# A two-layer decoder kernel: ScalarE subtracts the last four heads' maxima in most tiles of cross attention, and the matmuls for the value rows move to a later place

## The edit

In layer 0 and in tiles 3 to 7 of layer 1, DVE subtracts the maxima of 12 heads instead of 16. For the other four heads ACT reads the scores from PSUM and takes the exponential with the negated maximum as its bias, in four instructions of 128x77. The scale 1/sqrt(8) moves from the exponential into the queries. PE waits for both engines (`probs_ready` and `high`) before it overwrites the scores. The matmuls of the value rows leave the levels: those of sequence 0 stand before the first query of layer 0, those of sequence 1 before the scores of tile 3, in the place of 14 warm matmuls; ACT's copies and POOL's masked products move with them. In layer 1 the warm matmuls stand before the first scores, parts of the attention change places, and the queries of the second sequence are made earlier. The key masks move from tile 3 of layer 0 to the mixture of experts.

```diff
+HV = H - GH
+
+
+def parted(l, i):
+
+    return l == 0 or i >= 3
+
+
+def partings(g):
+
+    return sum(parted(n // NT, n % NT) for n in range(g))
+
+
...
-VREP_AT = (((3, 0), (3, 2 * P), (1, 0)), ((0, 0), (0, 2 * P), (3, 0)))
+VREP_AT = (((3, 0), (1, 0), (2, 0)), ((6, 0), (6, 2 * P), (7, 0)))
...
-A_BANK = ((5, 6, 5, 6, 5, 6, 5), (5, 6, 4, 5, 6, 4, 6))
+A_BANK = ((5, 6, 5, 6, 5, 6, 5), (5, 6, 7, 5, 6, 4, 6))
...
-FILL_GLA = (5, 2, 5, 4, 7)
+FILL_GLA = (5, 4)
...
             def values(l, b):
 
-                pool.wait_ge(s.vr_kept, b + 1)
+                pool.wait_ge(s.vr_kept, NJ * (b + 1))
                 m = wk("summask") if l == 0 else rowm1[:, b, :, :].rearrange("p m f -> p (m f)")
                 pool.tensor_tensor(
                     vblk[:, l, b, :, :].rearrange("p j (g f) -> p j g f", g=NG // 2),
                     vrep_sb[:, b, :, l * D:(l + 1) * D].rearrange("p j (g f) -> p j g f", g=NG // 2),
                     m.rearrange("p (j one f) -> p j one f", j=NJ, one=1).broadcast_to([P, NJ, NG // 2, 2 * GF]), ALU.mult).then_inc(s.vb_ready, 1)
 
-            for b in range(B):
-                key_blocks(0, b)
-            for b in range(B):
-                values(0, b)
-            for b in range(B):
-                key_blocks(1, b)
+            for l in range(2):
+                for b in range(B):
+                    key_blocks(l, b)
+            values(0, 0)
...
             pool.dma_start(whi[:, :, :], ffn0.rearrange("p (e m i) -> p e (m i)", e=E0, m=3)[:, :, 0:2 * I0]).then_inc(s.w_hi, 16)
             add_bias(0, 0)
+            values(0, 1)
             add_bias(0, 1)
-            pool.wait_ge(s.rowm, 1 + B)
-            for b in range(B):
-                values(1, b)
...
+            pool.wait_ge(s.rowm, 1 + B)
+            for b in range(B):
+                values(1, b)
...
-            for b in range(B):
-                act.wait_ge(s.vrep, b + 1)
-                for j, (k, at) in enumerate(VREP_AT[b]):
-                    last = act.copy(vrep_sb[:, b, j, :], bank[k][:, at:at + 2 * D])
-                last.then_inc(s.vr_kept, 1)
+            def value_rows(b, js):
+
+                for j in js:
+                    k, at = VREP_AT[b][j]
+                    act.wait_ge(s.vrep, NJ * b + max(i for i in range(NJ) if VREP_AT[b][i][0] == k) + 1)
+                    act.copy(vrep_sb[:, b, j, :], bank[k][:, at:at + 2 * D]).then_inc(s.vr_kept, 1)
+
+            for l in range(2):
+                last = act.mul(bqs[:, l:l + 1], wk(f"bq{l}"), XSCALE)
+            last.then_inc(s.bq_scaled, 1)
...
             def query0(u):
 
                 act.wait_ge(s.q_mm, u + 1)
+                if u == 0:
+                    act.wait_ge(s.bq_scaled, 1)
                 act.activation(qT[:, u // 2, (u % 2) * 2 * P:(u % 2 + 1) * 2 * P], bank[7 if u else 0][:, 0:2 * P], ACT.Identity,
-                               bias=wk("bq0")).then_inc(s.xq_ready, 1)
+                               bias=bqs[:, 0:1], scale=XSCALE).then_inc(s.xq_ready, 1)
...
             def query1(b):
                 act.wait_ge(s.q_mm, queries(1, b) + 1)
                 act.wait_ge(s.score, TPB * (b + 1))
-                act.activation(qT[:, b, :], bank[7 if b else 5][:, :], ACT.Identity, bias=wk("bq1")).then_inc(s.xq_ready, 1)
+                act.activation(qT[:, b, :], bank[7 if b else 5][:, :], ACT.Identity, bias=bqs[:, 1:2], scale=XSCALE).then_inc(s.xq_ready, 1)
...
@@ -572,7 +592,19 @@
 
                 g = l * NT + i
                 act.wait_ge(s.probs_ready, g + 1)
-                act.activation(probs[:, g % 2, :], probs[:, g % 2, :], ACT.Exp, scale=XSCALE).then_inc(s.exp_ready, 1)
+                n = (HV if parted(l, i) else H) * KEYS
+                act.activation(probs[:, g % 2, 0:n], probs[:, g % 2, 0:n], ACT.Exp).then_inc(s.exp_ready, 1)
+
+            def last_heads(l, i):
+
+                g = l * NT + i
+                act.wait_ge(s.rmax, g + 1)
+                if g >= 2:
+                    act.wait_ge(s.pT, NJ * (g - 1))
+                for h in range(GH):
+                    last = act.activation(probs[:, g % 2, (HV + h) * KEYS:(HV + h + 1) * KEYS], bank[NG - 1][:, h * KEYS:(h + 1) * KEYS],
+                                          ACT.Exp, bias=rowmax[:, g % 2, HV + h:HV + h + 1])
+                last.then_inc(s.high, 1)
...
                         turned_probs(l, i - 1, 0)
+                        if i < NT and parted(l, i):
+                            last_heads(l, i)
                         turned_probs(l, i - 1, 1)
...
+                    if (l, i) == (0, 2):
+                        value_rows(1, (0, 1, 2))
                     if i < NT:
+                        if (l, i) == (0, 0):
+                            last_heads(l, i)
                         probs_exp(l, i)
...
             ln_rstd(LN_X0, 0)
+            value_rows(0, (0, 1))
             ln_out(LN_X0, 0)
             ln_rstd(LN_X0E, 0)
+            value_rows(0, (2,))
             query0(0)
...
                 if lv == 3:
 
-                    dve.wait_ge(s.bo_mm, 1)
-                    bo = work_sb[:, WORK["bo0"][0]:WORK["bo0"][0] + 2 * D]
-                    dve.tensor_tensor(bo, bo, bank[2][:, 0:2 * D], ALU.add).then_inc(s.bo_ready, 1)
+                    dve.wait_ge(s.w_mm, 1)
                     dve.tensor_tensor(woutc[:, :], wln[:, :], bank[2][:, 2 * D:3 * D], ALU.add).then_inc(s.w_c, 1)
 
+            dve.wait_ge(s.bo_mm, 1)
+            bo = work_sb[:, WORK["bo0"][0]:WORK["bo0"][0] + 2 * D]
+            dve.tensor_tensor(bo, bo, bank[3][:, 0:2 * D], ALU.add).then_inc(s.bo_ready, 1)
...
-                        dve.tensor_reduce(mx, sc, AX.X, ALU.max).then_inc(s.rmax, 1)
+                        dve.tensor_reduce(mx, sc, AX.X, ALU.max, negate=True).then_inc(s.rmax, 1)
                         if (l, i) == (1, 1):
                             attention(1, 1)
                         if (l, i) == (1, 2):
                             attention(1, 2)
+                        if (l, i) == (1, 3):
+                            ln_norm(LN_X1, 1, X)
                         dve.wait_ge(s.rmax, g + 1)
                         if g >= 2:
                             dve.wait_ge(s.pT, NJ * (g - 1))
+                        m = NG - 1 if parted(l, i) else NG
                         dve.tensor_tensor(
-                            probs[:, g % 2, :].rearrange("p (m h k) -> p m h k", m=NG, h=GH), sc,
-                            mx.rearrange("p m (h one) -> p m h one", one=1).broadcast_to([P, NG, GH, KEYS]),
-                            ALU.subtract).then_inc(s.probs_ready, 1)
+                            probs[:, g % 2, 0:m * GK].rearrange("p (m h k) -> p m h k", m=m, h=GH), sc[:, 0:m],
+                            mx[:, 0:m].rearrange("p m (h one) -> p m h one", one=1).broadcast_to([P, m, GH, KEYS]),
+                            ALU.add).then_inc(s.probs_ready, 1)
...
-                        if i == 3:
-                            key_masks()
...
-                        if i == 0:
+                        if i == 1:
                             attention(1, 0)
                         if i == 2:
                             attention(1, 3)
                             dve.wait_ge(s.x_att, B)
-                            ln(LN_X1, 1, X)
+                            ln_moments(LN_X1, 1, X)
...
+                if i == 3:
+                    key_masks()
...
                 if lv == 3:
 
                     pe.wait_ge(s.kT_ready, 1)
-                    for l in range(2):
-                        mm(bank[2][:, l * D:(l + 1) * D], wk(f"bv{l}").broadcast_to([P, P]), wk(f"wo{l}"))
                     pe.wait_ge(s.minus, 1)
                     pe.wait_ge(s.w_ln, 1)
-                    last = mm(bank[2][:, 2 * D:3 * D], minus[:, :], wln[:, :])
-                    last.then_inc(s.bo_mm, 1)
-                if 1 <= lv <= 2:
-
-                    b = lv - 1
-                    pe.wait_ge(s.v_ready, B)
-                    pe.wait_ge(s.k_ready, B)
-                    pe.wait_ge(s.q_ready, B)
-                    if b:
-                        pe.wait_ge(s.vr_kept, b)
-                    wv = work_sb[:, WORK["wv0"][0]:WORK["wv0"][0] + 2 * D]
-                    for j, (k, at) in enumerate(VREP_AT[b]):
-                        o = bank[k][:, at:at + 2 * D]
-                        if j < 2:
-                            for odd in range(2):
-                                w0 = (j * P + odd * REST) % KEYS
-                                last = mm(o.rearrange("p (n two f) -> p n two f", two=2, f=GF)[:, :, odd, :], both[:, b, w0:w0 + P],
-                                          wv.rearrange("p (n two f) -> p n two f", two=2, f=GF)[:, :, odd, :])
-                        else:
-                            w0 = j * P % KEYS
-                            last = mm(o, both[:, b, w0:w0 + P], wv)
+                    mm(bank[2][:, 2 * D:3 * D], minus[:, :], wln[:, :]).then_inc(s.w_mm, 1)
+
+            def value_rows(b, js):
+
```

(69 more changed lines are left out.)

## The program it belongs to

```python
x = x + L0_attn(layernorm(x))                  # gated linear attention
x = x + L0_xattn(ctx, ctx, layernorm(x), mask) # 16 heads of 8 channels, 77 keys
x = x + L0_ffn(layernorm(x))                   # 8 experts, 2 chosen
x = x + L1_attn(layernorm(x))                  # one head, softmax over all scores
x = x + L1_xattn(layernorm(x), ctx, ctx, mask1)
x = x + L1_ffn(layernorm(x))                   # 8 experts with a capacity

# a cross attention, both layers:
q = heads(query @ Wq + bq) / sqrt(8);  k = heads(key @ Wk + bk);  v = heads(value @ Wv + bv)
scores = where(mask, -1e18, q @ k.T)
out = merge(softmax(scores) @ v) @ Wo + bo
```

## Where the time went without the edit

| | us |
|---|---|
| median of 3 runs | 286.35 (286.31 to 286.75) |
| the profiled execution | 286.91 |
| its span | 285.1 |

### Its profile

One profiled execution on the slowest core, in us unless ns is written; L12 is line 12 of the kernel. 1 busy time (PEld: TensorE's weight loads), 2 busy tenths in 40 slices (PEclk: granted clock), 3 DMA queues, 4 the chain that ended last, 5 costly groups with the idle time before them and its releaser, 6 DMA issues.

```text
span 285.1 us, 5532 instructions
## 1 busy us (share of the span) xinstructions
PE 262.4 (92%) x2111; PEld 204.0 (72%) x2116; DVE 180.8 (63%) x511; ACT 139.1 (49%) x273; POOL 59.9 (21%) x76
## 2 busy tenths in 40 slices
PE   7899989889999999999999999698889898989994
PEld 2589986646656797888878888366455565889983
DVE  5457769998684656666654638867867759833322
ACT  2643515757775563253643474256677733344210
POOL 1635792015911001000000000101100014290000
PEclk9999999999999999999999999999999999999999
DMA  6890008100000000000000002910000000000002
GB/s 200 312 375 14 1 2 253 46 0 2 2 1 2 0 2 0 2 1 0 0 2 0 3 0 74 442 76 0 2 0 2 2 0 3 0 1 2 0 2 74
DMA packets 4106, 13.57 MB, mean 48 GB/s; under 512 B 240, under 2 KB 2304, under 8 KB 3696
## 3 DMA queue, kind: packets, MB, share of 16 engines
q1 hardware_dynamic: 2832, 10.48, 9.9%
q0 software_dynamic: 1248, 2.73, 3.2%
HBM read 12.69 MB, written 0.52 MB: 46 GB/s over the span
## 4 chain that ended last, share of the span: by engine, by line
PE 70%; DVE 13%; ACT 6%; issue 5%; DMA 2%; POOL 2%; POOLq 0%; SPq 0%; DVEq 0%; ACTq 0%
PE banks L1181 62%; PE banks L1439 4%; DVE rowmax L1032 3%; DVE region_c L1040 3%; PE banks L1199 2%; DMA early_sb<-in_early 2%; PE banks L1686 2%; POOL region_c L432 1%; DVE disp L976 1%; DVE stats L733 1%; ACT L657 1%; DVE X L1112 1%; ACT nT L458 1%; POOL region_a L361 1%; DVE amax L990 1%
## 5 line engine op out<-in xcount | busy, mean ns | idle before, releaser
L1181 PE MATMUL banks<-region_a 128*128 128x128 f32 (+3 forms) x316 | 41.4, 281 | 1.0 <-DVE region_a L1166 0.5
L1181 PEld LDWEIGHTS banks<-region_a 128*128 128x128 f32 x316 | 38.7, 191 | 3.3 <-issue 1.2
L657 ACT ACTIVATE region_a<-banks 128x512 f32<-128x512 f32 x32 | 19.0, 598 | 40.8 <-PE banks L1181 40.7
L1094 DVE TENSOR_TENSOR region_a<-banks,region_a 128x512 f32<-128x512 f32 x32 | 22.0, 688 | 22.9 <-ACT region_a L657 22.6
L1181 PEld LDWEIGHTS banks<-region_b,region_a 128*128 128x128 f32 x256 | 30.9, 192 | 1.9 <-issue 0.5
L1181 PE MATMUL banks<-region_b,region_a 128*128 128x128 f32 x256 | 31.3, 275 | 0.0
L1439 PE MATMUL banks<-early_sb,region_c 128*128 128x128 f32 (+1 forms) x160 | 24.8, 282 | 4.6 <-ACT region_c L575 1.7
L1181 PE MATMUL banks<-xhi,whi 128*128 128x512 f32 x64 | 27.5, 430 | 0.4 <-DVE region_a L1094 0.2
L1032 DVE TENSOR_REDUCE rowmax<-banks 128x16 f32<-128x1232 f32 x16 | 22.9, 1434 | 6.8 <-PE banks L1181 6.8
L1439 PEld LDWEIGHTS banks<-early_sb,region_c 128*128 128x128 f32 (+1 forms) x160 | 16.8, 138 | 12.6 <-issue 3.2
L1181 PE MATMUL banks<-xlo,whi 128*128 128x512 f32 x64 | 25.3, 395 | 0.0
(11 more groups left out here) (180 smaller groups left out, 445.8 us busy)
## 6 DMA issues: line engine op xcount, KB each, us to landing
region_e<-in_ffn SPq DMA_DIRECT2D x1, 4096.0 KB, 13.4
region_b<-in_ffn SPq DMA_DIRECT2D x1, 3072.0 KB, 11.4
whi<-in_ffn POOLq DMA_DIRECT2D x1, 2048.0 KB, 8.7
work_sb<-in_work SPq DMA_DIRECT2D x1, 1305.0 KB, 8.7
X<-in_x SPq DMA_DIRECT2D x2, 256.0 KB, 3.1
out<-X SPq DMA_DIRECT2D x2, 256.0 KB, 2.4
early_sb<-in_early SPq DMA_DIRECT2D x1, 448.5 KB, 5.8
padmask_sb<-in_padmask POOLq DMA_DIRECT2D x1, 384.0 KB, 3.8
```

Of the source, the lines that this page charges most:

```text
L657: act.activation(gact[:, u % 2, :], bank[2 * (u % 2)][:, :], ACT.Silu).then_inc(s.act, 1)
L1094: dve.tensor_tensor(hid[:, i % 2, c, :], bank[2 * (u % 2) + 1][:, :], gact[:, u % 2, :], ALU.mult).then_inc(s.hid, 1)
L1181: return pe.matmul(o, lhsT=l, rhs=r, start=start, stop=stop, **kw)
```

## Measured

Faster: a run takes 1.3% less time than it did.

The changed kernel has two times. Four executions took 282.76, 282.89, 290.39 and 291.39 us, with a mean granted clock of PE of 0.998, 1.000, 0.964 and 0.959; beside them the kernel before took 286.49 us (286.31 to 286.75). The ratio to before is 0.987 (0.985 to 0.990) for the executions at full clock alone; the other two were 3.9 and 4.9 us slower than before. Over all ten executions that this study has of the changed kernel, six had the lower clock (289.80 to 291.39 us) and four the full one (282.59 to 282.89 us). The mean of all ten is 287.3 us, so the change as it stands is no gain. The profiled execution has the lower clock, and so has every trace of this kernel here.

A forecast was written before the change was run, and what follows sets the result against it. It took PE to bound the levels, and the loop of scores, maxima and subtraction to limit layer 0's first cross-attention tiles. 2.1 - 0.6 + 1.0 + 1.0 = 3.5 us gave 282.9 us, with 290.3 us on the other side.

The forecast's parts named there:

- the way to the other side: Cross attention: small exponentials run behind ACT's copies, scores wait, 13 tiles lose 0.5 us each: 290.3 us; no chance given.
- Levels: In the levels, two value-row blocks of 1.54 us leave PE; 2.1 of the 3.1 us counted as gain.
- the late levels' pace: In the levels without value rows, handing over between PE, DVE and POOL leads, at 2.13 us a level.
- The value rows' return: Before layer 0's first queries, ACT's copies of the returned matmuls stand in the way: 0.6 us back.
- The split of the maxima: Cross attention: 0.36 us a tile in four tiles of layer 0 and two of layer 1, halved to 1.0 us.
- the half: Cross attention: the 2.1 us counted over six tiles cut to 1.0 us, PE nearly full and ACT in order later.
- Layer 1: In layer 1, earlier queries and warm matmuls before the first scores hide waits: 1.0 us together.
- the earlier queries: In layer 1, queries made earlier hide 0.70 us of ACT.
- warm matmuls that fill a wait: In layer 1, warm matmuls before the first scores hide a similar wait; 1.0 us together with the earlier queries.

The follow-up runs named there:

- a second kernel with the same filling: The changed kernel with value-row matmuls put back into the levels, and layer 1's cross attention beginning as before the change: 285.02 us, ratio to before 0.992.

## Review

### Why the prediction was right at full clock, and what it left out

The prediction was 282.9 us, with 282.6 to 282.9 measured in the executions at full clock. It left out that the change makes PE's clock fall in other executions, which then take 290 to 291 us, more than the 286.5 us before. The prediction had named 290.3 us too, as the way to the other side in which ACT's small exponentials hold up 13 tiles. That this is the time of the slower executions is chance: they lose it in the levels and right behind them, and cross attention ran at full clock in the traces, with the split costing 0.2 us in layer 0's last four tiles and 0.4 us at one tile of layer 1.

**The main cause of the two times is the levels without the value rows.** The change took two blocks of matmuls of 1.54 us out of the levels of the gated linear attention. In six of ten executions PE's mean granted clock was then 0.959 to 0.964; in the three of them that have a trace it went to 0.50 (1.2 GHz) between 24 and 26 us and came back when the levels were over, 20 to 24 us later. Each of the six lost 7 to 9 us. With those matmuls put back into the changed kernel, their results unused, the clock stayed full in all four executions (283.59 us), and in all nine of a second kernel with the same filling. With the move alone made in the kernel before, the mean clock was 0.954 and 0.965 in two of four, and with all 16 maxima subtracted by DVE in the changed kernel it was 0.962 to 0.965 in three of four. The kernel before never had a mean clock below 0.992 in the 21 executions of these comparisons. That PE's work in the levels decides is thus shown from both sides; why it happens in one execution and not in the next is not, nor whether it is the gap ahead of the fall or the kind of matmul that matters.

The prediction treated the blocks as time on a full engine only. They were also what kept the engine full: in the 4 us before the fall PE was busy for 3.68 us, mostly with the levels' matmuls of 64 columns, against 4.00 in the kernel before. That alone does not bring the fall: with the value rows moved and nothing else, an execution with the same 3.68 us kept the full clock. The Trainium skill says, in "TensorE: Matmul & The Clock Gate", section "Part 1: The HAM clock gate", that the throttled state is the default and activity releases it, with a gate that has these two rates. The traces agree on the two rates, 0.50 and 1.00; that activity releases it they do not bear out simply, since the clock stayed at 0.50 for 23.6 us in which the records show PE busy throughout. The Trainium skill, on the same page in "HAM oscillation — how this bites in real kernels", ties the fall to idle gaps of PE; here the longest gap in the 4 us ahead of the fall was 0.32 us, in a stretch in which PE was 92% busy. The measurement decides: busy time in the records was no safe sign of a clock that holds.

The sum itself was 2.1 - 0.6 + 1.0 + 1.0 = 3.5 us, and 3.7 to 4.0 us were measured. Its terms were not all of the right size:

- **Levels, 2.1 us expected, 0.9 to 1.4 measured.** The prediction took the late levels' pace of 2.13 us for all of them; by its own rows, 3.11 us a level with a block, that gives 2.0. With the value rows moved and nothing else, the early levels ran at 2.33 us, because DVE's multiplication is late there by 0.2 to 0.3 us, and the levels were 1.4 us shorter in the trace (18.04 against 19.40). Putting the blocks back into the changed kernel cost 0.9 us in time.
- **The value rows' return, 0.6 us expected, 0.25 measured.** From PE's first turning of the attention's output (start of L1327 before, of L1386 here) to the first maxima of layer 0 the kernel before took 7.51 us, and the changed kernel with the blocks in both places 7.76:

```profile
42.67 0.41 PE L1327 MATMUL banks<-early_sb,region_a 128*128 128x128 f32 x2 [0.20 <-DVE region_a L857]
```

```profile
41.55 0.41 PE L1386 MATMUL banks<-early_sb,region_a 128*128 128x128 f32 x2 [0.20 <-DVE region_a L899]
```

  The maxima start at 50.18 and 49.31 us. Another part of the change, which the sum left out, hides this: the matmuls for the output's bias also left the levels. The level in which they stood takes 2.09 us from its first matmul to that of the next, 2.45 before, and up to that turning the kernel with the blocks in both places is 0.3 us faster (24.29 and 23.98 us from the levels' first matmuls). From the levels' first matmuls to the first maxima that makes 31.80 us before and 31.74 with the change and the blocks.
- **The split of the maxima, 1.0 us expected, 1.0 to 1.2 measured, in part by luck.** Without it the changed kernel took 283.74 us in its one execution at full clock, against 282.7; the traces say 1.2. The prediction counted 0.36 us in each of six tiles and halved the sum without a row for the half. The instructions' own times came out as reasoned: the subtraction went from 1,442 to 1,120 ns. Four small exponentials took about 0.97 us on the chain where 0.8 was estimated, and the large one fell from 1,227 to 1,007 ns. Groups by shape of layer 0's cross attention, with the split and the filled levels (busy us, mean ns, idle before):

```profile
L1085 DVE TENSOR_TENSOR region_c<-banks,rowmax 128x924 f32<-128x924 f32 x8 | 9.0, 1120 | 0.3
L597 ACT ACTIVATE region_c<-region_c 128x924 f32<-128x924 f32 x8 | 8.1, 1007 | 0.0
L606 ACT ACTIVATE region_c<-banks,rowmax 128x77 f32<-128x77 f32 x32 | 7.8, 333 | 0.1
```

  The last column has turned over: before, ACT was idle for 2.8 us ahead of its exponentials, waiting for DVE; now it is idle for 0.0 us. Where DVE was the limit, from the first to the fourth tile of layer 0, the stretch shrank from 13.37 to 12.40 us, 0.32 us a tile. In the four tiles behind it nothing was gained (17.80 to 17.98). The chain of waits there, same kernel (start us, us, what):

```profile
75.54 1.45 DVE rowmax L1074
...
77.02 0.97 ACT region_c L606 x4
77.99 0.47 ACT region_a L555
...
78.48 0.39 ACT logsum L561
...
78.89 0.43 ACT rsum L565
...
79.34 0.42 DVE headsT L1053
79.77 1.36 DVE rowmax L1074
```

  After the maxima the chain goes through ACT: small exponentials, a copy, logarithm and exponential of the sums, then DVE's heads, and only then the next maxima. That is near the way to the other side that the prediction named, though here the maxima wait for DVE's heads and not the scores for ACT, at 0.17 us for four tiles instead of 0.5 us a tile. In layer 1, where the prediction counted 0.36 us in each of two tiles, the split lost 0.38 us from the third tile's maxima to the fifth's (12.57 to 12.95) and gained 0.18 behind them. Another 0.3 us came at the end of each cross attention, which was not foreseen: the last tile's subtraction is 0.32 us shorter, and DVE's next work follows it. The stretch from layer 0's last maxima to layer 1's first went from 102.35 to 102.04 us with the split, and the one from layer 1's last maxima to the end from 64.22 to 63.90.
- **Layer 1, 1.0 us expected, 1.2 to 1.4 measured, mostly from another place.** The prediction put 0.7 us on the earlier queries. Without the split, the tiles around them took 12.57 us instead of 12.67. The rest of its 1.0 us was for warm matmuls that fill a wait. The gain is at the beginning: with the warm matmuls back behind the first scores and the attention's value matmuls ahead of the second scores, the kernel took 285.02 us instead of 283.59, and the step between the first two maxima was 5.41 us instead of 4.03. Of these 1.4 us PE's timeline puts 0.5 on the warm matmuls, which the prediction named, and 0.9 on the value matmuls, which it did not; 0.2 us were lost again in the tiles behind.

So the terms' errors partly cancelled, and that the sum came within 0.5 us is luck in part: the levels gave 0.7 to 1.2 us too little, the return of the value rows cost 0.35 less than charged, the bias matmuls gave 0.3 that no term had, and layer 1 gave 0.2 to 0.4 more. The measured parts add up to between 3.2 and 4.1 us.

### What to carry to other kernels

Before moving matmuls out of a stretch, ask what else PE does there: work that looks like a cost on a full engine can be what holds the clock, and on this kernel 0.9 us gained in the levels stood against 7 to 9 us lost in six of ten executions. Judge such a change by several executions with the clock of each, as a single one shows either time. When a loop is shortened by handing work to a second engine, look at what that engine does next on the chain: here the hand-over paid in the tiles where VectorE was the limit, gave nothing in those where ScalarE's copies and logarithms stood behind it, and cost 0.38 us where a copy that TensorE waits for stood behind it.

### What the runs showed of the hardware that was not expected

- PE's granted clock fell to 0.50 behind 4 us in which the records show PE busy for 92% of the time, and stayed there for 23.6 us in which they show it busy throughout. In all four traces with the fall it rose while PE ran matmuls of 128 columns, behind the levels' matmuls of 64.
- The same instructions in the same order kept the full clock in 4 executions and lost it in 6.
- Four ScalarE instructions of 128x77 from PSUM have a mean of 333 ns each in the records, but follow one another within 0.97 us: they overlap, so their sum overstates their cost on the chain.
